# Attention pairs written out in sequence, and a causal convolution split differently between VectorE and ScalarE

**Trace summary.** The page is one execution under the profiler, slowest core; times in us unless marked ns, Lnnn a source line. Parts: engine busy times, 40 slices in busy tenths (PEclk is TensorE's granted clock), DMA queues, the critical chain, the costliest instruction groups (busy, mean ns, idle before and its releaser), DMA issues. The chain is left out here.

```text
span 3218.6 us, 49096 instructions
## 1 busy us (share of the span) xinstructions
PE 2649.4 (82%) x15621; PEld 981.6 (30%) x15621; DVE 2392.2 (74%) x2921; ACT 1863.1 (58%) x3200; POOL 1453.7 (45%) x2030
## 2 busy tenths in 40 slices
PE   6799999995597599999999529677877787998776
PEld 3122222222275222222222228223323232333222
DVE  6899999974174698888887622769999975447568
ACT  3599999992142298889889104355555541113343
POOL 4666666631653655655553047047777740000000
PEclk9799999997798699999999659879999998998798
DMA  4111111116232301111111321201000000000000
GB/s 128 39 30 25 24 24 29 28 34 118 68 89 77 113 22 24 26 26 26 26 28 38 95 70 35 78 17 39 7 7 14 7 0 1 0 0 12 0 1 26
DMA packets 160293, 116.83 MB, mean 36 GB/s; under 512 B 65301, under 2 KB 138901, under 8 KB 159856
## 3 DMA queue, kind: packets, MB, share of 16 engines
q1 hardware_dynamic: 123312, 75.29, 9.0%
q0 software_dynamic: 36800, 39.15, 4.4%
HBM read 64.26 MB, written 45.67 MB: 34 GB/s over the span
## 5 line engine op out<-in xcount | busy, mean ns | idle before, releaser
L774 DVE TENSOR_REDUCE a_att_mx<-a_att_s 128x2 f32<-128x1024 f32 x960 | 1119.6, 1218 | 126.7 <-PE a_att_s L649 124.6
L753 ACT ACTIVATE a_att_pt<-a_att_st 128x512 f32<-128x512 f32 x2048 | 1086.1, 604 | 111.3 <-PE a_att_st L678 98.0
L678 PE MATMUL a_att_st<-a_qst,a_kst 50*128 50x512 bf16 x2048 | 654.9, 390 | 26.8 <-issue 20.4
L665 PE MATMUL a_att_av<-a_att_pt,a_att_vst 128*32 128x256 f32 (+1 forms) x7168 | 637.8, 428 | 8.2
L649 PE MATMUL a_att_s<-a_kst,a_qst 48*128 48x512 bf16 x2048 | 588.3, 401 | 61.8 <-PEq L312 31.6
L2327 POOL TENSOR_TENSOR g_xn<-m2s_hs,m2s_cb 128x1024 f32<-128x1024 f32 x128 | 300.9, 2356 | 118.9 <-DVE m2s_hs L2294 67.6
L678 PEld LDWEIGHTS a_att_st<-a_qst,a_kst 50*128 50x128 bf16 x2048 | 157.2, 94 | 576.3 <-ACT a_att_pt L753 469.1
L2294 DVE TENSOR_TENSOR_SCAN m2s_hs<-m2s_da,m2s_bps 128x1024 f32<-128x1024 f32 x128 | 292.7, 2287 | 4.4
L2210 PE MATMUL m2s_yps<-g_xn,g_ident 128*128 128x512 f32 x512 | 242.8, 597 | 0.9
L665 PEld LDWEIGHTS a_att_av<-a_att_pt,a_att_vst 128*32 128x32 f32 x7168 | 143.8, 108 | 325.2 <-ACT a_att_pt L753 194.8
L530 POOL TENSOR_TENSOR g_area<-g_area 128x512 f32<-128x512 f32 (+3 forms) x256 | 177.9, 695 | 143.6 <-ACT g_area L744 128.5
(11 more groups left out here) (470 smaller groups left out, 3874.3 us busy)
## 6 DMA issues: line engine op xcount, KB each, us to landing
a_qst<-a_qstk POOLq DMA_DIRECT2D x124, 64.0 KB, 2.3
a_kst<-a_kstk POOLq DMA_DIRECT2D x124, 64.0 KB, 2.4
f_xs<-f_sent SPq DMA_DIRECT2D x20, 396.0 KB, 3.9
a_qstk<-a_qkv_part SPq DMA_DIRECT2D x16, 384.0 KB, 2.9
f_sent<-f0r_zero SPq DMA_DIRECT2D x1, 5148.0 KB, 22.4
a_kstk<-a_qkv_part SPq DMA_DIRECT2D x32, 128.0 KB
a_kstk<-a_qkv_part SPq DMA_DIRECT2D x16, 256.0 KB
g_xn<-a_att_oev SPq DMA_DIRECT2D x256, 16.0 KB
```

Of the source, the lines that this page charges most:

```text
L665: mm = pe.matmul(av[32 * gr:32 * gr + 32, at], vst[u][:, kt, h, :], pt[:, 4 * (kt % 4) + 2 * half + h, at], start=kt == 0, stop=kt == 7)
L678: pe.matmul(st[:, e % 3, :], kst[u][64 * h:64 * h + STACK, kt * P:(kt + 1) * P], qst[u][64 * h:64 * h + STACK, half * CH:(half + 1) * CH], ...
L753: act.activation(pt[:, e % 16, :], st[:, e % 3, :], ACT.Exp, scale=scale).then_inc(exp_done, 1)
L774: dve.tensor_reduce(mx[:, par, 2 * cut:2 * cut + 2], s1[:, cut % 2, :, :], AX.X, ALU.max).then_inc(s1_used, 1)
```

**Old kernel.**

| what | value |
|---|---|
| time, median of 3 | 3225.14 us (3222.21 to 3225.42) |
| the profiled execution's own time | 3220.38 us |
| its span in the trace | 3218.6 us |
| mean granted TensorE clock | 0.908 |
| TensorE matmul busy | 2649.4 us (82%), 15621 instructions |
| VectorE busy | 2392.2 us (74%), 2921 |
| ScalarE busy | 1863.1 us (58%), 3200 |
| GpSimd busy | 1453.7 us (45%), 2030 |
| instruction queues q8 and q14 | 1.82 MB in 111 packets, 0.57 MB in 70 packets |

**Computes.**

```python
# layers 0 and 1: attention, 16 heads, 1024 queries by 1024 keys, 4 sequences
attn = jnp.einsum('bhqd,bhkd->bhqk', q, k) * scale
attn = jax.nn.softmax(attn.astype(jnp.float32), axis=-1)
ctx = jnp.einsum('bhqk,bhkd->bhqd', attn, v)
return ctx @ Wo + bo
# layer 2 (layer 3 is alike, with z left as it is here)
xz = x @ W_in
xb, z = jnp.split(xz, 2, axis=-1)                 # 256 channels each
xp = jnp.pad(xb, ((0, 0), (D_CONV - 1, 0), (0, 0)))
xc = sum((xp[:, k:k + L, :] * conv_w[:, k] for k in range(D_CONV))) + conv_b
xb = silu(xc)
```

**Modification.** The loops over the middle 24 pairs become Python loops: the same instructions are emitted for each of the 24 pairs in turn, on TensorE, ScalarE, VectorE and SyncE, with constants where registers stood. In the convolution stage the loops are written out too. ScalarE now copies x from PSUM into the padded buffer and makes the newest tap (k = 3) straight from PSUM with a scale per channel; VectorE adds the other three taps to it; the accumulators and the PSUM tiles of x and z are double-buffered by chunk.

```diff
@@ -588,7 +588,7 @@
                 for n in range(2):
                     rows(n, n, 16 * (n // 2 + 1))
-                with sp.Fori(0, BATCH - 1) as b:
+                for b in range(0, BATCH - 1):
                     for hp in range(PAIRS):
                         result(b, hp)
                         rows(PAIRS * b + hp + 2, hp + 2, 16 * (PAIRS // 2 * b + (hp + 2) // 2 + 1))
@@ -707,7 +707,7 @@
                         first_cut(n, n, 1, cut)
                 for u in range(4):
                     pair(0, u, None, u > 0)
-                with pe.Fori(1, NPAIR // 4 - 1) as m:
+                for m in range(1, NPAIR // 4 - 1):
                     for u in range(4):
                         pair(m, u, None, True)
                 for u in range(4):
@@ -757,7 +757,7 @@
                 move(1)
                 for u in range(4):
                     pair(0, u, u > 0)
-                with act.Fori(1, NPAIR // 4 - 1) as m:
+                for m in range(1, NPAIR // 4 - 1):
                     for u in range(4):
                         pair(m, u, True)
                 for u in range(4):
@@ -811,7 +811,7 @@
                 reduce_units(1, 1, 3, LEAD)
                 for u in range(4):
                     step(0, u)
-                with dve.Fori(1, NPAIR // 4 - 1) as m:
+                for m in range(1, NPAIR // 4 - 1):
                     for u in range(4):
                         step(m, u)
                 for u in range(2):
@@ -1955,12 +1955,13 @@
     with Stage(nc, name) as s:
         win, cw, cb = (w.tiles[x] for x in ("win", "cw", "cb"))
         xb = s.sb("xb", [P, 2, BATCH, SEQ + 3])
-        acc = s.sb("acc", [P, 2, 4, CH])
+        acc = s.sb("acc", [P, 2, 2, 4, CH])
         zt = s.sb("zt", [P, 2, 2, CH]) if z_kept is None else None
-        ps = s.ps("ps", [P, 6, CH])
-        padded, prod = s.sem("padded"), s.sem("prod")
-        xb_done, tap, z_done, silu_done = (s.sem(x) for x in ("xb_done", "tap", "z_done", "silu_done"))
+        px, pz = s.ps("px", [P, 2, 2, CH]), s.ps("pz", [P, 2, 2, CH])
+        padded, x_ready, z_ready = s.sem("padded"), s.sem("x_ready"), s.sem("z_ready")
+        xb_done, newest, tap, z_done, silu_done = (s.sem(x) for x in ("xb_done", "newest", "tap", "z_done", "silu_done"))
         z_stored = [s.sem(f"z_stored{u}") for u in range(2)]
+        cols = lambda c: slice(c * CH, (c + 1) * CH)
         with nc.Block() as block:
             @block.sync
             def _(sp):
@@ -1968,10 +1969,9 @@
                     weights.load(sp)
                 if z_kept is None:
                     zs = z_dram.rearrange("(x p) t -> p x t", p=P)
-                    with sp.Fori(0, BATCH) as b:
-                        for u in range(2):
-                            sp.wait_ge(z_done, 4 * b + 2 * u + 2)
-                            sp.dma_start(zs[:, :, chunk(2 * b + u)], zt[:, u, :, :]).then_inc(z_stored[u], 16)
+                    for c in range(NCH):
+                        sp.wait_ge(z_done, 2 * c + 2)
+                        sp.dma_start(zs[:, :, cols(c)], zt[:, c % 2, :, :]).then_inc(z_stored[c % 2], 16)
                     for u in range(2):
                         sp.wait_ge(z_stored[u], 16 * BATCH)
@@ -1982,61 +1982,75 @@
             @block.tensor
             def _(pe):
                 pe.wait_ge(w.here, w.all)
-                with pe.Fori(0, BATCH) as b:
-                    for u in range(2):
-                        x = g.xn[:, chunk(2 * b + u)]
-                        for i in range(4):
-                            if i == 0:
-                                pe.wait_ge(xb_done, 4 * b)
-                            if i == 2:
-                                pe.wait_ge(z_done, 4 * b + 2 * u)
-                            bank = 2 * u + i if i < 2 else 2 + i
-                            pe.matmul(ps[:, bank, :], win[:, i, :], x, start=True, stop=True).then_inc(prod, 1)
+                for c in range(NCH):
+                    for i in range(2):
+                        if c >= 2:
+                            pe.wait_ge(xb_done, 2 * (c - 2) + i + 1)
+                            pe.wait_ge(newest, 2 * (c - 2) + i + 1)
+                        pe.matmul(px[:, c % 2, i, :], win[:, i, :], g.xn[:, cols(c)], start=True, stop=True).then_inc(x_ready, 1)
+                    for i in range(2):
+                        if c >= 2:
+                            pe.wait_ge(z_done, 2 * (c - 2) + i + 1)
+                        pe.matmul(pz[:, c % 2, i, :], win[:, 2 + i, :], g.xn[:, cols(c)], start=True, stop=True).then_inc(z_ready, 1)
             @block.vector
             def _(dve):
                 dve.wait_ge(padded, 1)
                 dve.wait_ge(w.here, w.all)
-                with dve.Fori(0, BATCH) as b:
-                    for u in range(2):
+                for c in range(NCH):
+                    b, u = c // 2, c % 2
+                    if c >= 2:
+                        dve.wait_ge(silu_done, 2 * (c - 1))
+                    for k in range(3):
                         for i in range(2):
-                            dve.wait_ge(prod, 8 * b + 4 * u + i + 1)
-                            dve.tensor_copy(xb[:, i, bass.ds(b, 1), 3 + u * CH:3 + (u + 1) * CH],
-                                            ps[:, 2 * u + i, :].unsqueeze(1)).then_inc(xb_done, 1)
-                        dve.wait_ge(silu_done, 4 * b + 2 * u)
-                        for k in range(4):
-                            for i in range(2):
-                                src = xb[:, i, bass.ds(b, 1), u * CH + k:(u + 1) * CH + k].squeeze(1)
-                                if k == 0:
-                                    dve.wait_ge(xb_done, 4 * b + 2 * u + i + 1)
-                                    dve.tensor_scalar(acc[:, i, 0, :], src, cw[:, i, 0:1], None, ALU.mult).then_inc(tap, 1)
-                                else:
-                                    dve.wait_ge(tap, 16 * b + 8 * u + 2 * (k - 1) + i + 1)
-                                    dve.scalar_tensor_tensor(out=acc[:, i, k, :], in0=src, scalar=cw[:, i, k:k + 1],
-                                                             in1=acc[:, i, k - 1, :], op0=ALU.mult,
-                                                             op1=ALU.add).then_inc(tap, 1)
+                            if k == 0:
+                                dve.wait_ge(xb_done, 2 * c + i + 1)
+                                dve.wait_ge(newest, 2 * c + i + 1)
+                            else:
+                                dve.wait_ge(tap, 6 * c + 2 * (k - 1) + i + 1)
+                            dve.scalar_tensor_tensor(out=acc[:, i, c % 2, k + 1, :], in0=xb[:, i, b, u * CH + k:(u + 1) * CH + k],
+                                                     scalar=cw[:, i, k:k + 1], in1=acc[:, i, c % 2, k, :],
+                                                     op0=ALU.mult, op1=ALU.add).then_inc(tap, 1)
             @block.scalar
             def _(act):
+                def split(c):
+                    b, u = c // 2, c % 2
+                    for i in range(2):
+                        act.wait_ge(x_ready, 2 * c + i + 1)
+                        act.copy(xb[:, i, b, 3 + u * CH:3 + (u + 1) * CH], px[:, c % 2, i, :]).then_inc(xb_done, 1)
+                        if c >= 2:
+                            act.wait_ge(tap, 6 * (c - 2) + 1 + i)
+                        act.activation(acc[:, i, c % 2, 0, :], px[:, c % 2, i, :], ACT.Copy,
+                                       scale=cw[:, i, 3:4]).then_inc(newest, 1)
+                def gate(c):
+                    for i in range(2):
+                        act.wait_ge(z_ready, 2 * c + i + 1)
+                        if z_kept is None:
+                            if c >= 2:
+                                act.wait_ge(z_stored[c % 2], 16 * (c // 2))
+                            act.activation(zt[:, c % 2, i, :], pz[:, c % 2, i, :], z_func).then_inc(z_done, 1)
+                        else:
+                            act.activation(z_kept[:, i, cols(c)], pz[:, c % 2, i, :], z_func).then_inc(z_done, 1)
+                def silu(c):
+                    for i in range(2):
+                        act.wait_ge(tap, 6 * c + 4 + i + 1)
+                        act.activation(xs[:, i, cols(c)], acc[:, i, c % 2, 3, :], ACT.Silu,
+                                       bias=cb[:, i:i + 1]).then_inc(silu_done, 1)
                 act.preload_act_table_set("silu_and_others")
                 act.wait_ge(w.here, w.all)
-                with act.Fori(0, BATCH) as b:
-                    for u in range(2):
-                        for i in range(2):
-                            act.wait_ge(prod, 8 * b + 4 * u + 3 + i)
-                            if z_kept is None:
-                                act.wait_ge(z_stored[u], 16 * b)
-                                act.activation(zt[:, u, i, :], ps[:, 4 + i, :], z_func).then_inc(z_done, 1)
-                            else:
```

(14 more changed lines are left out.)

**Outcome.** Faster: a run takes 1.8% less time than it did.

The kernel after the change takes 3164.97 us (3164.07 to 3166.58, 4 runs), and the kernel before, beside it, 3224.52 us (3222.21 to 3225.42, 4 runs). The ratio is 0.9817, with a 95% interval from 0.9804 to 0.9829: 59.6 us less. The forecast was 3162 us.

What follows compares the result with a forecast made beforehand. TensorE was taken to set the pace in the attentions and VectorE in the convolutions, with ScalarE the new pace there. 3225.1 - 40 (second attention) - 23 (both convolution stages) = 3162 us, range 3150 to 3190.

Steps and rivals of the forecast that it cites:

- The first attention gives nothing: First attention's loop: four pairs take 76.0 us with 75.0 us of TensorE busy, so writing it out saves nothing.
- The second attention gives 40 us: Second attention's loop: about five slow TensorE branches of 4 to 5 us, each with half clock behind; 40 us off.
- ScalarE's new pace is 4.55 us per chunk: Convolution stages: SiLU 1.37, z 1.06 and four more instructions 2.12 us on ScalarE set the pace, where 5.96 stood.
- a stage gains about 12: Each convolution stage: eight chunks give 11.3 us, and less of a start-up, about 12 in all.
- the start-up was forecast to shrink: Convolution stages: less of a start-up was to lift each stage's gain from 11.3 to about 12 us.
- the 1 to 2 us foreseen: First of the two convolution stages: the last z store starts later against the end, giving back 1 to 2 us.
- The way to a slower time: Both attentions: TensorE stalls fetching written-out code, 12 times 6.6 us, giving 3241 us; chance of slower by over 0.2%: 0.03.
- attention term: Both attentions' middle pairs written out: 40 us off, all of it from the second attention.
- convolution term: Both convolution stages together: 23 us off, after 1 to 2 us given back in the first.

**Why the prediction was right, and which of its terms were off.**

The kernel went from 3224.5 to 3165.0 us, ratio 0.9817 (0.9804 to 0.9829); the prediction said 3162 with a range of 3150 to 3190. The main cause is that five branches of TensorE in the second attention's loop are gone, which took 4.6 to 5.0 us each because the loop's instructions were fetched again in every iteration, and with them the half clock behind each: 38.6 us, against 59.6 in all. The second cause is the convolution's pace, which went from 5.96 to 4.27 us per chunk: 22.3 us over two stages.

**The first attention gives nothing.** Right: its middle 24 pairs, those of the loop, took 457.4 us in a loop and 457.5 us written out. A loop whose body is still held in TensorE's instruction buffer costs 0.22 us for each branch, and none of that is seen in the pace of the pairs.

**The second attention gives 40 us, by five slow branches with half clock behind each.** Right, a little too large: 38.6 us. Written out alone, with the convolutions as before, the attentions brought the kernel to 0.9882 (0.9866 to 0.9899) of its time. The stretch at half clock was read right as well: behind the first slow branch TensorE worked 9 us at a granted clock of 0.51. The prediction counted on the written-out code and did not ask why one loop was slow and its twin fast. The experiments answer it: the loop is slow by its place in the program. With every loop kept and 100 instructions of satisfied waits put ahead of the second loop, in TensorE's program alone, its branches fell to 0.21 us, its instruction fetches from 52 to 6 and its 24 pairs from 495.9 to 457.4 us, and the kernel took 3190.8 us where 3218.2 stood, with some 10 us for the added waits in it. With the first loop moved by 37 instructions, to the place that the second had against the blocks of 256 in which instructions are fetched (within an instruction or two), the first took 495.2 us with 52 fetches and the second 457.3 us. So the change did not remove a cost of loops; it removed a cost of a loop whose 1602 instructions stood so that TensorE's buffer could not hold them. The exact edge is not measured: of six starts seen, one was slow in two different attentions, and places 37 instructions before it and 43 behind it were fast. That it is the number of blocks touched, seven or eight, fits all six if the first start is chosen to suit, but is not shown by itself.

**ScalarE's new pace is 4.55 us per chunk, and a stage gains about 12.** The gain was nearly right, 10.3 and 12.0 us, but by luck: errors of both signs cancel. The pace came out at 4.27 us from start to start. The four added instructions took 2.10 of it, as forecast (2.12); the two SiLUs took 1.22 and the two instructions on z 0.95, where their recorded lengths of 1.37 and 1.06 had been counted, which overlap with the next instruction. From the first chunk's SiLU to the last's the first of the two stages took 26.4 us instead of 41.7, 15.3 less: five of the seven intervals took 4.27 us and the last two 2.2 and 2.9, as ScalarE has no chunk left to split there. The price of that is paid ahead: the start-up was forecast to shrink and grew by 3.8 us, since ScalarE now splits three chunks before its first SiLU (13.0 us after the stage's start, 9.3 before). The end grew by 1.2 us in the first of the two stages, where the last store of z is waited for, within the 1 to 2 us foreseen for it; the second stage stores no z. 15.3 - 3.8 - 1.2 makes the measured 10.3 us. With the convolutions' loops alone written out the kernel stayed at 0.9993 (0.9983 to 1.0002), so the moved work and its buffers carry this part; which of the two carries how much is open.

**The way to a slower time, a stall on fetching the written-out code.** It did not come: 34 and 33 fetches in the two middle stretches and no pair above 19.3 us. Its price was too small by the prediction's own reading: 6.6 us is the 40 shared among six, while the slow branches were five and cost 7.7 us each. The Trainium skill, "Runtime: NRT & Kernel Launch", section "Instruction fetch mechanics", says that the next block is fetched while the current one is executed; that agrees with these pairs.

The remaining difference between forecast and measurement, 3 us, is the 1.4 us of the attention term and 0.7 of the convolution term, and about a microsecond elsewhere. The traces show scatter of that size and more: the second attention's loop starts at 1198.1 us in the kernel before, and at 1200.5 and 1202.7 in two kernels that differ from it only behind that point. The two traces compared here are 55.6 us apart and not 59.6, as the traced execution of the kernel before took 3220.4 us and its second attention's middle began 5.2 us earlier than in the trace after the change.

**What to carry to other kernels.**

When two stages run the same loop and one is slower, look at the branches' durations and at the instruction queue's packets by stretch before blaming data or clock: a branch of microseconds with fetches in every iteration, 4.6 to 5.0 us with 7 to 9 packets here, is a body that the engine's buffer does not hold, and such a loop can flip with an edit ahead of it, as this one did with 37 instructions. Write it out; a shorter body should help too, but was not tried. Do not credit or blame the edit that merely moved it. In a stage paced by one engine, move work to the idle one until both are nearly equal, and count the longer start-up as well as the pace.

**What the runs showed of the hardware that was not expected.**

- A loop of 1602 instructions on TensorE, 102 KB at 64 bytes each (a fetch of 16384 bytes for every 256), ran five iterations without one fetch, or was fetched again in every iteration, by its place alone: 0.22 against 4.3 to 5.2 us per taken branch. ScalarE's and VectorE's branches of the same loops took 0.04 to 0.07 us in both.
- A stall of TensorE of about 4.8 us was followed by 9 us at a granted clock of 0.51, so it cost 7.7 us in all (the mean of five; the 9 us are of the first).
- Wait instructions on TensorE whose semaphores had long arrived started 0.11 us apart, in a stage where TensorE was on the path: 100 of them delayed the next stage by 9.8 us.
- Some 190 register and wait instructions per iteration on TensorE cost nothing where it was busy with matmuls: 457.4 us with them, 457.5 and 457.3 without most of them.
